# Extra TensorE multiplications into an unused bank between the additive stage and the dense stage

## The edit

In front of the dense stage TensorE waits for each of the eight exponentials in turn, and after each makes two multiplications of the identity with 448 columns of the weights `wqkv1`. After `c_wb_taken` it waits for `c_shares` too, and makes four more. All write bank 7, and nothing reads them: the dense scores overwrite the bank. Nothing else is changed.

```diff
         def dense_tensor(pe):
             pe.wait_ge(weights_d_in, 16 * 5)
 
+            for b in range(B):
+                pe.wait_ge(c_exp, b + 1)
+                for k in range(2):
+                    pe.matmul(ps[7][:, 0:4 * T], ident, wqkv1[:, k, 0:4 * T], start=True, stop=True)
             for u in range(2):
                 pe.wait_ge(c_wb_taken[u], PAIRS)
+            pe.wait_ge(c_shares, 1)
+            for k in range(4):
+                pe.matmul(ps[7][:, 0:4 * T], ident, wqkv1[:, k % 2, 0:4 * T], start=True, stop=True)
 
             def turn_xn(p):
```

## The computation

```python
# additive stage
txt_proj = jnp.einsum('btd,de->bte', textual_features, Ws)
feat_proj = jnp.einsum('bfd,de->bfe', features, W)
h = jnp.tanh(txt_proj[:, None, :, :] + feat_proj[:, :, None, :] + b)
rho = jnp.einsum('bftd,d->bft', h, w[:, 0]) + (1.0 - qm)[:, None, :] * NEG
att = jax.nn.softmax(rho, axis=-1)
txt_h = jnp.einsum('bft,btd->bfd', att, textual_features)
w_s = jnp.tanh(jnp.einsum('bfd,od->bfo', txt_h, Wcw) + bcw)
b_s = jnp.tanh(jnp.einsum('bfd,od->bfo', txt_h, Wcb) + bcb)
x = x + jnp.tanh(g_xattn[1]) * (w_s * features + b_s)
# dense stage, on X = layernorm(x)
Q, K, V = jnp.split(jnp.einsum('bth,hnd->bntd', X, wqkv), 3, axis=-1)
Q, K = rope(Q), rope(K)
att = where(causal, einsum('bnqd,bnkd->bnqk', Q, K) / sqrt(64), -inf)
out = softmax(att) @ V ... @ wo
```

## The kernel as it stood

| | us |
|---|---|
| median of 3 runs | 624.26 (622.92 to 624.82) |
| the profiled execution's own time | 621.93 |
| span of its profile | 620.2 |
| PE busy | 465.1 (75%) |
| PE weight loads | 252.5 (41%) |
| DVE busy | 345.7 (56%) |
| ACT busy | 279.3 (45%) |
| POOL busy | 221.1 (36%) |

### Its profile

How to read it: one execution, slowest core, us unless ns; L and a number is a source line. 1 busy time by engine, 2 the same in 40 slices (tenths; PEclk the granted TensorE clock), 3 DMA queues, 4 the chain that set the end, 5 groups by cost and what they waited for, 6 DMA issues and landing times.

```text
span 620.2 us, 10326 instructions
## 1 busy us (share of the span) xinstructions
PE 465.1 (75%) x2671; PEld 252.5 (41%) x2671; DVE 345.7 (56%) x1308; ACT 279.3 (45%) x700; POOL 221.1 (36%) x221
## 2 busy tenths in 40 slices
PE   3778698687679999979587878770588899778725
PEld 2345354353344443446322222220465666548312
DVE  3542533435306777843289999978855633741223
ACT  1553463655513100023399999984134443513400
POOL 3334233332403000011299999955153424100100
PEclk9979989799778988989989999996599999868555
DMA  9920100000023000003420000000000000000062
GB/s 259 403 74 1 50 0 25 25 0 0 1 60 84 0 0 0 2 25 94 140 64 0 1 0 0 0 0 1 2 1 1 2 2 1 1 1 1 1 118 59
DMA packets 11323, 23.20 MB, mean 37 GB/s; under 512 B 2116, under 2 KB 9189, under 8 KB 10565
## 3 DMA queue, kind: packets, MB, share of 16 engines
q1 hardware_dynamic: 10276, 21.25, 11.4%
q10 hardware_dynamic: 1008, 1.53, 0.8%
HBM read 20.91 MB, written 1.86 MB: 37 GB/s over the span
## 4 chain that ended last, share of the span: by engine, by line
issue 34%; PE 30%; POOL 14%; DVE 9%; ACT 9%; DMA 2%; POOLq 1%; DVEq 1%; ACTq 0%; SPq 0%
POOL H L1284 6%; ACT H L1255 5%; POOL score_sb L167 4%; PE front L1565 4%; PE bank L1198 3%; PE front L1638 3%; PE bank L1219 2%; PE front L1579 2%; PE bank L1960 1%; PE front L1190 1%; DVE weighed L1362 1%; PE front L1522 1%; DMA region<-z_rows 1%; POOL KBD L541 1%; DVE ROTB L1748 1%
## 5 line engine op out<-in xcount | busy, mean ns | idle before, releaser
L1255 ACT ACTIVATE H<-H 128x1792 f32<-128x1792 f32 x68 | 108.0, 1681 | 4.0 <-DVE H L1284 4.0
L1284 POOL TENSOR_TENSOR H<-TT,FT 128x784 f32 x68 | 100.2, 1497 | 22.9 <-issue 21.6
L1219 PE MATMUL bank<-H,w_rep 128*32 128x448 f32 x544 | 66.8, 565 | 27.2 <-ACT H L1255 25.8
L1284 DVE TENSOR_TENSOR H<-TT,front 128x1008 f32 x69 | 81.2, 1200 | 10.0 <-issue 5.0
L167 POOL TENSOR_TENSOR score_sb<-score_sb,recip_sb 112x500 f32<-112x500 f32 (+1 forms) x36 | 34.7, 970 | 97.0 <-DVE recip_sb L145 97.0
L176 ACT ACTIVATE score_sb<-score_sb,max_sb 112x125 f32<-112x125 f32 (+1 forms) x136 | 52.1, 386 | 20.1 <-DVE max_sb L140 19.9
L483 POOL TENSOR_TENSOR rstd<-var_eps 112x2 f32<-112x2 f32 x16 | 11.3, 707 | 137.4 <-DVE var_eps L454 119.0
L100 PE MATMUL bank<-consts,score_sb 112*125 112x112 f32 (+1 forms) x136 | 26.9, 327 | 24.0 <-POOL score_sb L167 24.0
L133 DVE CUSTOM_DVE_ANT_0 score_sb<-bank,MB 112x125 f32<-112x125 f32 x128 | 29.3, 284 | 24.4 <-issue 24.4
L634 PE MATMUL bank<-KBD,QT 128*112 128x500 f32 x64 | 38.6, 698 | 2.3 <-DVE max_sb L133 2.0
L100 PEld LDWEIGHTS bank<-consts,score_sb 112*125 112x125 f32 (+1 forms) x136 | 21.5, 220 | 43.3 <-POOL score_sb L167 37.8
(11 more groups left out here) (251 smaller groups left out, 865.0 us busy)
## 6 DMA issues: line engine op xcount, KB each, us to landing
region<-in_ctxT SPq DMA_DIRECT2D x16, 375.0 KB, 3.6
region<-rows_dram SPq DMA_DIRECT2D x2, 1312.5 KB, 8.9
region<-in_weT SPq DMA_DIRECT2D x1, 2048.0 KB
wqkv<-in_wqkv SPq DMA_DIRECT2D x1, 1536.0 KB, 14.8
wqkvm<-in_wqkvm SPq DMA_DIRECT2D x1, 1536.0 KB, 14.6
qmask_i<-in_qmask SPq DMA_DIRECT2D x1, 1312.5 KB, 8.3
z_rows<-region SPq DMA_DIRECT2D x2, 448.0 KB, 3.2
region<-z_rows SPq DMA_DIRECT2D x8, 112.0 KB
```

Of the source, the lines that this page charges most:

```text
L1219: last = pe.matmul(ps[4 + v][32 * q:32 * q + 32, 0:4 * T], w1_rep[:, e, :], H[v][:, e, 4 * q:4 * q + 4, :].rearrange("p k t -> p (k t)"), ...
L1255: act.activation(h, h, ACT.Tanh).then_inc(c_tanh, 1)
L1284: eng.tensor_tensor(H[v][:, e, lo:lo + n, :], t, f, ALU.add).then_inc(done, 1)
```

## Forecast, written ahead of the run

TensorE bounds nothing at the change, waiting 22.55 us for the softmax, but partly bounds the stretch behind, at a fallen clock. The sum was 624.3 less about 1.6 us; it predicted 622.6 us, range 621.0 to 624.2.

## On the chip

Faster: a run takes 0.95% less time than it did.

The changed kernel took 617.38 us (median of 5 runs, 616.78 to 619.41) against 623.91 us (median of 5, 621.77 to 624.82): a ratio of 0.9905, 95% interval 0.9879 to 0.9932. The profiled execution took 616.78 us with a span of 615.0 us, 5.2 us less than the span before. The mean granted clock of the five executions was 0.902 to 0.905, against 0.882 in the profiled execution before. Measured once more, beside 29 executions of the kernel before, the changed kernel took 622.01 us (617.16 to 625.84, twelve executions) against 623.78 us, a ratio of 0.9981 (0.9939 to 1.0023). The ratios are those on record; they are not worked out from the two medians and so differ a little from their quotient.

What follows compares the result with a forecast made beforehand.

Steps and rivals of the forecast that it cites:

- The fallen clock costs the first blocks time: Dense stage start: transposes and most of the first four blocks run at 1.2 instead of 2.4 GHz; warm, 1.4 to 1.7 us earlier.
- At most about 3 us idle, less than the 4 us for which the clock held: Between additions ending by 440 us and transposes at 441.2 us: idle too short to drop the clock; dense stage starts at full clock.
- What follows moves up with it: Behind the first four blocks: values, scores and what follows start earlier by the same saving, since TensorE is the chain there.
- the forecast's 1.6 us: Whole kernel: the saving of the first four dense blocks, about 1.6 us, taken off 624.3 us.
- The strongest way to slower: Additions at the lower clock throughout take some 36 us from 421.3 us, delay transposes about 16 us: 640 us; slower 0.07.

## Afterwards

### Why the prediction was right about the first blocks and wrong in its time

The main cause of the measured gain is the clock in batches 6 and 7 of the dense stage, about 100 us behind the end of the added multiplications, and not at the start of the dense stage, where the prediction looked for it. In the profiled execution TensorE's granted clock stayed at its upper level, 2.4 GHz, up to 548 us, where before it fell to 1.2 GHz at 539 us; from the first scores to the routing (the head of the sparse attention, behind the dense one) this gave 3.32 us of the 5.2 us between the two spans. In the kernel before without the change, but with small extra multiplications (fillers) in the idle places of batches 5 to 7, this part took 92.13 us, the changed kernel's 92.16, against 95.48 before. Batches 5 to 7, where TensorE has only short jobs and pauses, are called the sparse stretch below, and the added multiplications the warm-up. The medians differ by 6.5 us; what made up the 1.3 us beyond the two traced executions is not shown.

**The fallen clock costs the first blocks time: right.** The prediction put the loss in the first four blocks of queries and keys at 1.4 to 1.7 us. With the pause ahead of the first transposes filled but for 0.44 us, three blocks took 4.81 us at the full clock, and the scores started 1.67 us earlier, counted from the end of the additive loop.

**"At most about 3 us idle, less than the 4 us for which the clock held": this step failed.** The additions ended at 438.17 us, TensorE paused for 2.61 us, the clock was still full at the transposes, and fell to half behind 443 us, in the middle of the first block. It rose again by 447 us, when it had risen before too. So the changed kernel gained 0.64 us where 1.6 were forecast, and the same when the changed kernel was run again, where the pause was 2.69 us (36.26 us from the end of the additive loop to the first scores in both, against 36.90). In another execution with the same warm-up, again after 2.69 us of pause, the clock was low from 444.4 to 451.2 us, the four blocks took 9.10 us, more than the 8.33 before, and nothing was gained (37.54 us). The prediction took the 4 us, read off one execution, as a span that a pause has to exceed. They are no fixed span: in the traced execution of the kernel before with a 1 us delay in batch 1 of the dense stage, which differs from it only behind the first scores, the additive loop ended at 420.22 us and the clock fell at 422.62 us, 2.40 us later. In the kernel before it was 4.39 us (418.65 to 423.04). The fall is worked out from the mean clock of its slice (third from the end), with 1.00 ahead of it and 0.50 behind it:

```profile
419.58 0.64 PE L1211 MATMUL bank<-consts,R 128*112 128x128 f32 x4 [0.25 <-DVE R L1329]
```

```profile
422.00:423.00 1.00, 0.00 (x0) 0.00 (x0) 0.79 (x2) 0.70 (x2) 1.00 (x2) 0.81 0.00 0
```

The Trainium skill, "TensorE: Matmul & The Clock Gate", section "What's actually happening", says that the window in which the engine's activity is watched runs freely and isn't reset when a kernel starts. Falls 2.40 and 4.39 us behind the same work agree with that; no run here shows the monitor itself.

**"What follows moves up with it": this step failed, and it is the one that set the time.** The prediction carried the saving of the first blocks unchanged to the end. The lead, 0.36 us of which lie ahead of the change, did stay for 83 us: it was 0.99 us at the first scores and 0.97 us at the projection of batch 6. Then it became 4.31 us at the routing, as the clock fell before and didn't after. The windows of the kernel before showed a mean clock of 0.71 from 530 to 560 us, so this stretch had time to win or lose; no term of the sum stood for it.

**Is the later gain the change's own? In part at most.** That the place of the work against the clock's changes decides it is argued here, not shown. With the warm-up kept and batch 1 of the dense stage delayed by about 1 us, the clock fell in the sparse stretch again, scores to routing took 96.54 us, and the kernel 624.54 us against 622.9, with none of ten executions under 623.69. With the warm-up lengthened up to the transposes, the clock fell there too in the traced execution (95.66 us), and the kernel took 622.02 us. With the fillers in both kernels, the warm-up was worth 0.69 us in the first blocks by the traces and nothing later, with medians of 619.18 and 620.56 us for the kernel with the warm-up and without it. And the changed kernel measured again took 622.01 us against 623.78: near the forecast's 1.6 us in size, with an interval that includes no difference. Part of the first measurement's 6.5 us is thus luck: the clock held in all five executions, if the mean of 0.902 to 0.905 is read so. In the repeat four of twelve stood at 0.901 or more. Of the 60 executions of the kernel before that ran beside the experiments, three stood at 0.888 or more, the level of the six faster ones with fillers and no warm-up, so the change seems to make a held clock more common. That rests on mean clocks, not on traces of each, and the mean clock is no sure sign: with the longer warm-up one execution at 0.903 took 623.78 us, and an earlier stretch that no change touches, 200 to 300 us, stood at 0.93 in three traces and at 0.95 in the others. Beside this, the end of the additive loop, which no change here touches, lay anywhere from 418.30 to 422.13 us, earliest in the first trace of the changed kernel; the repeat's traced execution, with a held clock, took 3.2 us longer, 2.30 of them up to that end and most of the rest in a longer wait for a transfer (11.86 against 10.96 us).

**What stays open.** A delay of 2.8 us in the kernel before was to bring the held clock by place alone, and did not (625.81 us): the delay made the clock fall at 472.9 us, in a pause of its own. So a pure move of place that makes the kernel before faster was not shown; what is shown is that the same warm-up does and doesn't come with a held clock, and that the held clock comes without it. How often the changed kernel holds it is settled by no run, and whether the chip has a part in the 617.38 and 622.01 us of the two measurements isn't either.

**The strongest way to slower** did not come about: the forecast's worst case had the additions at the lower clock throughout. They ran at it only in their first pairs (a mean clock of 0.50 from 423 to 426 us), took 17 us in all and ended 2.61 us ahead of the transposes.

### What to carry to other kernels

A warm-up pays only if it reaches up to the work that it is for: of 1.67 us, a pause of 2.61 us left 0.64, pauses of 2.69 us left 0.64 in one execution and nothing in another, and a pause of 0.44 us left all. Don't take the span for which the clock outlasted one pause in one trace as safe: behind the same work it was 4.39 us in one execution and 2.40 us in another. Look along the whole span for stretches where the granted clock hangs by little, because they can swamp a small change: here a delay of about 1 us ahead of one came with 3.5 us more inside it. Try filling those stretches themselves, and keep such a result apart from the change's own worth. When the clock decides, compare many executions, and their mean clocks: five of the changed kernel said 0.9905, twelve said 0.9981.

### What the runs showed of the hardware

How long TensorE's clock outlasts the end of its work differs from execution to execution: behind the same last products of the additive loop it fell after 4.39 us in one trace and after 2.40 us in another. One kernel's executions can fall into two groups by their mean clock: with a delay of 1 us in the kernel before, four took 621.53 to 621.89 us at 0.889 to 0.890, and six took 624.85 to 630.52 us at 0.874 to 0.879. And a clock that is full when work resumes can still fall in the middle of it: behind a pause of 2.61 us it fell 2.3 us after the transposes had begun, and with three multiplications more, which left a pause of 0.44 us, it held. Multiplications that nobody reads, nine in three batches, in time that TensorE idled away, made the kernel before 0.41% faster (0.9959, 0.9923 to 0.9995).
